# ScalarE copies a fold placed behind the experts, the second batch's scores get a fourth bank, the first batch's exponential moves forward

## The edit

The fold's two transposes wait for the last hidden tile and so stand behind the experts; they write bank 5, ScalarE copies the result, TensorE multiplies, and ScalarE copies again. In TensorE's order this stands ahead of row 0's next values step. Row 1's scores get bank 7 as a fourth bank, its fourth unit (u == 3) waits until all of row 0's units are scaled, and a refill waits for one unit less. Row 0's two spare outputs share bank 4. In the router of row 0 the shift of the logits and their exponential come earlier; in the router of row 1 VectorE, not ScalarE, copies the transposed choice. STIR falls from 10 to 7; of the steps F in TensorE's order two go.

```diff
-WARM, KEEP, STIR = 24, 10, 10
+WARM, KEEP, STIR = 24, 10, 7
...
 TENSOR_ORDER = (
     "PAPPPAPAAPPAAWAAPAABAAABABAAAAAABAAAAKPAAPAAABBAABBAAABBABABBABBABABBABABBBBBBCABBBABBBBBBABBABKBBKB"
-    "KBWKKKKKKKKKKKKKKKKBKWBKKKKKKKKKKKKBWKKBKKKKKKKKKKKKKKKKKKKKKKKKKKKKKKKKKKKKKKKKKDCKKKCKCKKKKWWKKKKK"
-    "KKKKKKKCKKCKCKKCKKKKKKKCKKKCCKKKKKWCCKKKKCKKKKKKKKKFFFCCFFDCFDDCCCCFFFFDDDDCCDDDCDCCDDDDDCDDDCDDDCDD"
-    "DDDCDCDD"
+    "KBWKKKKKKKKKKKKKKKKBKWBKKKKKKKKKKKKBWKKBKKKKKKKKKKKKKKKKKKKKKKKKKKKKKKKKKKKKKKKKKDCKKKCKCKKKKWKKKKKK"
+    "KKKKKKCKKCKCKKCKKKKKKKCKKKCCKKKKKCCKKKKCKKKKKKKKKWFFFWCCFFDCFDDCCCCFFDDDDCCDDDCDCCDDDDDCDDDCDDDCDDDD"
+    "DCDCDD"
 )
...
-    "CCKKCKKBKKCCKKCKKCCKKKKKCKCCCKKCKKCWWKKKKKKKKKKKKWKKKKKCKCCKDDDCCCCCDDDDDDDDDCCDCDCCDCDDDCCCDCDDDDDD"
-    "DDCCCCDCCDDDDCCCCDDDDDDDDCDCDDD"
+    "CCKKCKKBKKCCKKCKKCCKKKKKCKCCCKKCKKCWKKKKKKKKKKKKKKKKKCKCCKDDDCCCCCDDDDDDDDDCCDCDCCDCDDDCCCDCDDDDDDDD"
+    "CCCCDCCDDDDCCCCDDDDDDDCDDCDDDD"
...
-    "KKKKKBKKKKKKCCKCKKKKKKKCKKCKKKKCKKCKCKKCKCKKCCKKKCCDCCDDCCCDDCDCCDDDDDDDDDDDDCDDDDCDDCCDDCDCDDD"
+    "KKKKKBKKKKKKCCKCKKKKKKKCKKCKKKKCKKCKCKKCKCKKCCKKKWCWWCDCCDDCCCDDCDCCDDDDDDDDDDDDCDDDDCDDCCDCDDCDD"
 )
...
-        wog_t = [y_nt[i][:, 0:P] for i in range(B)]
+        wog_t = y_nt[1]
         spent = late_at["w_o0"].start
-        wof = [late[:, spent + i * FFN1:spent + (i + 1) * FFN1] for i in range(B)]
+        wofs = late[:, spent:spent + B * FFN1].rearrange("p (i c) -> p i c", i=B)
...
-        RINGS = [[[bank[0], bank[1], bank[5], bank[6]], SCORE[0]], [SCORE[1], [bank[2], bank[5], bank[6]]]]
+        RINGS = [[[bank[0], bank[1], bank[5], bank[6]], SCORE[0]], [SCORE[1], [bank[2], bank[5], bank[6], bank[7]]]]
...
-        EXTRA = [[bank[7], bank[4]], bank[5:7]]
+        EXTRA = [[bank[4][:, 0:T], bank[4][:, T:2 * T]], [bank[5], bank[6]]]
...
-            if i == 0:
-                act_exp(act, i)
-            else:
-                act_drt(act, i)
-            yield
-            if i == 0:
-                act_drt(act, i)
-            else:
-                act_exp(act, i)
...
             act.wait_ge(*lg4_shifted(i, 1))
             act.wait_ge(*pjinv_ready(i, 1))
             for t in range(NT):
                 last = act.activation(ex4[i][:, t, :], lg4[i][:, t, :], ACT.Exp, scale=pj_inv[i][:, t:t + 1],
                                       accum_out=st4[i][:, 3, t:t + 1])
             last.then_inc(exp4_ready.of(i), 1)
+            if i == 0:
+                yield
+                act.wait_ge(*drt_done(i, 1))
+                act.activation(dr_t[i][:, :], SCORE[i][0][0:RTOT, 0:T], ACT.Copy).then_inc(drt_ready.of(i), 1)
...
+        def act_weights(act):
+
+            yield
+            act.wait_ge(prep["wof_pe"], 1)
+            act.activation(wog_t[:, :], bank[5][:, 0:T], ACT.Copy).then_inc(prep["wof"], 1)
+            yield
+            act.wait_ge(prep["wof_pe"], 2)
+            act.activation(wofs, bank[5][:, :].rearrange("p (i c) -> p i c", i=B)[:, :, 0:FFN1], ACT.Copy)\
+                .then_inc(prep["wof"], 1)
...
+            if n == 1 and i == B - 1:
+
+                pe.wait_ge(prep["wof"], 2)
...
-                    pe.wait_ge(*scaled(i, u - 2))
+                    pe.wait_ge(*scaled(i, u - ring + 1))
+            elif i == 1 and n == 1 and u == 3:
+
+                pe.wait_ge(*scaled(0, NU))
...
-                pe.wait_ge(prep["wof"], 2)
+                pe.wait_ge(prep["fold"], 2 * B)
...
+            pe.wait_ge(*hidden_ready(B - 1, NCH))
             for i in range(B):
-                last = pe.transpose(WOGT[i], w_og[i][:, :], identf[:, :])
+                last = pe.transpose(bank[5][:, i * P:(i + 1) * P], w_og[i][:, :], identf[:, :])
             last.then_inc(prep["wof_pe"], 1)
...
             pe.wait_ge(prep["wof"], 1)
             for i in range(B):
-                last = pe.matmul(WOF[i], wog_t[i], w_fold[i][:, :], start=i == 0, stop=i == 1, skip_group_check=True)
+                last = pe.matmul(bank[5][:, i * T:i * T + FFN1], wog_t[:, i * P:(i + 1) * P], w_fold[i][:, :],
+                                 start=i == 0, stop=i == 1, skip_group_check=True)
             last.then_inc(prep["wof_pe"], 1)
...
+            if i == 0:
+                dve_shift(dve, i, four)
+                yield
...
-            for t in range(NT):
-                last = dve.tensor_scalar(lg4[i][:, t, :], four[:, t, :], st4[i][:, 0, t:t + 1], None, ALU.subtract)
-            last.then_inc(lg4_shifted.of(i), 1)
-            yield
+            if i:
+                dve_shift(dve, i, four)
+                yield
+                dve.wait_ge(*drt_done(i, 1))
+                dve.tensor_copy(dr_t[i][:, :], SCORE[i][0][0:RTOT, 0:T]).then_inc(drt_ready.of(i), 1)
+                yield
...
+        def dve_shift(dve, i, four):
+
+            for t in range(NT):
+                last = dve.tensor_scalar(lg4[i][:, t, :], four[:, t, :], st4[i][:, 0, t:t + 1], None, ALU.subtract)
+            last.then_inc(lg4_shifted.of(i), 1)
...
-            yield
-            dve.wait_ge(prep["wof_pe"], 1)
-            for i in range(B):
-                dve.wait_ge(*logits_done(i, 1))
-                last = dve.tensor_copy(wog_t[i], WOGT[i])
-            last.then_inc(prep["wof"], 1)
-            yield
-            dve.wait_ge(prep["wof_pe"], 2)
-            for i in range(B):
-                last = dve.tensor_copy(wof[i], WOF[i])
-            last.then_inc(prep["wof"], 1)
```

More of the change, by code:

```diff
@@ L245, in build @@
         w_upg = [w_qkv0[0:RTOT, P + FFN1:2 * P + FFN1], w_up1]
-        wog_t = [y_nt[i][:, 0:P] for i in range(B)]
+        wog_t = y_nt[1]
         spent = late_at["w_o0"].start
-        wof = [late[:, spent + i * FFN1:spent + (i + 1) * FFN1] for i in range(B)]
+        wofs = late[:, spent:spent + B * FFN1].rearrange("p (i c) -> p i c", i=B)
+        wof = [wofs[:, i, :] for i in range(B)]
         x_bt = [h2[i][:, :, :].rearrange("p t c -> p (t c)") for i in range(B)]
@@ L289, in build @@
         BROW, MEAN = bank[4][:, 0:FFN1], bank[4][:, T:T + FFN1]
-        WOGT = [bank[4][:, i * P:(i + 1) * P] for i in range(B)]
-        WOF = [bank[4][:, i * T:i * T + FFN1] for i in range(B)]
         loads = {n: sem("ld_" + n) for n in ("first", "early", "late", "mod", "mod_rest", "wd30", "wd31", "wd32", "gu0", "gu1",
@@ L700, in _ @@
                                       "A": act_a(act, 0), "B": act_a(act, 1), "K": act_k(act),
-                                      "C": act_c(act, 0), "D": act_c(act, 1)})
+                                      "C": act_c(act, 0), "D": act_c(act, 1), "W": act_weights(act)})
         def pe_turn(pe, i, s):
@@ L868, in pe_gather @@
                 for t in range(NT):
-                    last = pe.transpose(EXTRA[i][0][:, t * P:(t + 1) * P], x_b[i][:, t, :], identf[:, :])
+                    pe.transpose(EXTRA[i][0][:, t * P:(t + 1) * P], x_b[i][:, t, :], identf[:, :])
+                for t in range(NT):
+                    last = pe.matmul(EXTRA[i][1][:, t * P:(t + 1) * P], identf[:, :], x_b[i][:, t, :], start=t == 0,
+                                     stop=False, skip_group_check=True)
                 last.then_inc(xbt_done.of(i), 1)
-                for t in range(NT):
-                    pe.matmul(EXTRA[i][1][:, t * P:(t + 1) * P], identf[:, :], x_b[i][:, t, :], start=t == 0,
-                              stop=False, skip_group_check=True)
             yield
```

## What the kernel has to compute

```python
x = x + ga * L0_attention(h)            # softmax, causal, 16 heads
x = x + gb * L0_experts(h)              # 8 experts, top 2, 128 -> 512 -> 128
x = x + ga * L1_attention(h)            # second layer
    num = 0.5 * (1.0 + scores * rsqrt(1.0 + scores * scores))
    probs = num / (sum(num) + eps)
    out = (probs @ v) @ w_out.T
h = layernorm(x) * (1 + cb) + sb
x = x + gb * L1_ffn(h)
    base = x @ W.T
    proj = l2norm(x @ Wp.T + bp); logits = proj @ l2norm(sim) * exp(temp)
    lw = softmax(logits); keep the top one
    res = sum_r ret[r] * ((x @ Wd[r].T) @ Wu[r].T)
    return base + res
```

## Where the time went without the edit

| what | value |
|---|---|
| median of 3 runs | 220.85 us (218.63 to 221.23) |
| the profiled execution's own time | 219.35 us |
| its span, slowest core (core 3) | 217.6 us |
| spans of the 8 cores | 215.0 to 217.6 us |
| TensorE busy | 188.1 us (86%) |
| VectorE busy | 143.3 us (66%) |
| ScalarE busy | 112.2 us (52%) |
| TensorE busy, 120 to 158 us | 38.00 of 38.00 us |
| TensorE busy, 172 to 180 us, granted clock | 7.94 of 8.00 us, 0.80 |
| ScalarE busy, 190 to 200 us | 8.60 of 10.00 us |

### Its profile

The page is one execution under the profiler, slowest core; times in us unless marked ns, Lnnn a source line. Parts: engine busy times, 40 slices in busy tenths (PEclk is TensorE's granted clock), DMA queues, the critical chain, the costliest instruction groups (busy, mean ns, idle before and its releaser), DMA issues.

```text
span 217.6 us, 4486 instructions; the slowest of 8 cores (215.0 to 217.6 us)
## 1 busy us (share of the span) xinstructions
PE 188.1 (86%) x1711; PEld 152.6 (70%) x1711; DVE 143.3 (66%) x440; ACT 112.2 (52%) x256; POOL 67.6 (31%) x91
## 2 busy tenths in 40 slices
PE   7687597599859999999999999999999598787864
PEld 5573564367535678999998999999998256354652
DVE  0235689968794378975357684759445769875874
ACT  2013754378117662235432334263787468889583
POOL 8801599703526600117301010000000551334300
PEclk9999589999996999999999999999999789999995
DMA  5999303101510500001200000000000000000001
GB/s 91 291 308 357 136 2 96 53 0 48 146 29 22 148 0 0 5 0 27 72 0 3 0 3 2 2 3 0 3 0 0 0 3 0 3 0 5 2 0 48
DMA packets 4853, 10.37 MB, mean 48 GB/s; under 512 B 608, under 2 KB 2016, under 8 KB 4704
## 3 DMA queue, kind: packets, MB, share of 16 engines
q1 hardware_dynamic: 4832, 10.09, 15.6%
HBM read 9.83 MB, written 0.26 MB: 46 GB/s over the span
## 4 chain that ended last, share of the span: by engine, by line
PE 63%; DVE 19%; ACT 7%; DMA 4%; issue 3%; SPq 2%; POOL 1%; ACTq 0%; DVEq 0%
PE bank L977 13%; PE bank L954 7%; PE bank L955 7%; PE bank L956 7%; DMA x_in<-in_L_attn_x 4%; DVE negmax L1297 4%; PE bank L718 4%; PE bank L846 3%; DVE probs L1458 3%; PE bank L795 2%; PE bank L738 2%; PE bank L863 2%; PE bank L849 1%; PE bank L799 1%; ACT w_down L603 1%
## 5 line engine op out<-in xcount | busy, mean ns | idle before, releaser
L669 ACT ACTIVATE silu_g<-bank 128x256 f32<-128x256 f32 x64 | 24.5, 386 | 41.8 <-PE bank L956 38.9
L954 PE MATMUL bank<-tt_hi,gu_hi 128*128 128x256 f32 x128 | 39.4, 308 | 0.6 <-DVE hidden L1412 0.5
L1412 DVE TENSOR_TENSOR hidden<-silu_g,bank 128x256 f32<-128x256 f32 x64 | 26.0, 417 | 20.7 <-ACT silu_g L669 20.4
L955 PE MATMUL bank<-tt_lo,gu_hi 128*128 128x256 f32 x128 | 35.8, 279 | 0.0
L956 PE MATMUL bank<-tt_hi,gu_lo 128*128 128x256 f32 x128 | 35.7, 279 | 0.0
L977 PE MATMUL bank<-w_down,hidden 128*128 128x128 f32 x256 | 34.4, 276 | 0.2
L977 PEld LDWEIGHTS bank<-w_down,hidden 128*128 128x128 f32 x256 | 31.3, 191 | 0.8 <-issue 0.5
L451 POOL TENSOR_SCALAR_AFFINE_SELECT probs<-probs 128x256 f32<-128x256 f32 (+1 forms) x24 | 13.1, 553 | 59.1 <-DVE probs L1458 59.1
L504 POOL TENSOR_TENSOR gu_lo<-ratio,gu_hi 128x512 fp32r<-128x512 f32 x16 | 20.2, 1277 | 24.6 <-ACT gu_hi L676 24.4
L954 PEld LDWEIGHTS bank<-tt_hi,gu_hi 128*128 128x128 f32 x128 | 24.2, 189 | 1.8 <-issue 1.2
L955 PEld LDWEIGHTS bank<-tt_lo,gu_hi 128*128 128x128 f32 x128 | 24.2, 189 | 0.2
(11 more groups left out here) (261 smaller groups left out, 393.0 us busy)
## 6 DMA issues: line engine op xcount, KB each, us to landing
ratio<-in_gu SPq DMA_DIRECT2D x16, 256.0 KB, 2.7
w_down<-in_L_ffn_down_proj SPq DMA_DIRECT2D x1, 2048.0 KB, 18.0
probs<-in_wd SPq DMA_DIRECT2D x3, 512.0 KB, 7.6
late<-in_late SPq DMA_DIRECT2D x1, 679.5 KB, 11.5
ratio<-in_wmod_b SPq DMA_DIRECT2D x1, 640.0 KB, 13.1
x_in<-in_L_attn_x SPq DMA_DIRECT2D x2, 128.0 KB, 8.0
out<-x_a SPq DMA_DIRECT2D x2, 128.0 KB, 1.9
ratio<-in_wmod_a SPq DMA_DIRECT2D x1, 128.0 KB, 6.2
```

Source lines behind the costliest of these rows:

```text
L669: act.activation(silu_g[:, c % 2, :], GU[i][c % len(GU[i])][:, 0:T], ACT.Silu).then_inc(silu_done.of(i), 1)
L954: pe.matmul(dst, gu_hi[:, n, c, :], tt_hi[i][:, :], start=True, stop=False, skip_group_check=True)
L955: pe.matmul(dst, gu_hi[:, n, c, :], tt_lo[i][:, :], start=False, stop=False, skip_group_check=True)
L1412: dve.tensor_tensor(hidden[:, (i * NCH + c) % HIDDEN, :], silu_g[:, c % 2, :], GU[i][c % len(GU[i])][:, T:2 * T], ALU.mult).then_inc(hidde ...
```

## On the chip

Change in run time: +1.1%.

| kernel | median | range | runs |
|---|---|---|---|
| before | 220.17 us | 218.45 to 221.48 | 13 |
| changed | 222.6 us | 221.05 to 225.32 | 13 |

The ratio of changed to before is 1.0111, with a 95% interval of 1.0077 to 1.0144. The two slowest runs of the changed kernel, 224.73 and 225.32 us, were in a slower state in which some cores show a lower clock, and the ratio leaves them out. The profiled execution of the changed kernel took 223.12 us; its slowest core, core 2, has a span of 221.4 us, against 217.6 us before.

A forecast was written before the change was run, and what follows sets the result against it. The prediction took TensorE as the bound among the experts, 38.00 of 38.00 us busy. Gains of 0.3, 0.4 and 0.3 us sum to 1.0 us, giving 219.8 us, between 217.6 and 221.5 us.

The forecast's parts named there:

- a sum of three gains: Whole kernel: 0.3 us net from moving the fold, 0.4 us from the fourth bank, 0.3 us at the end; 1.0 us together.
- the reading of the fourth bank: Row 1's scores: the bank frees scores that waited for VectorE, but ScalarE is the limit; 0.4 us gain at most.
- Experts, 0.9 us shorter: Experts on TensorE: fold's products (0.66 us) and two transposes (estimated 0.25 us) leave the stretch, ending it some 0.9 us earlier.
- 0.65 us lost behind the experts: Behind the experts: products and constant matmuls follow ScalarE's copy, so row 0's values start 0.65 us later; net gain 0.3 us.
- End, 0.3 us: Kernel's end: earlier exponential starts row 1's table load sooner, the choice's copy leaves ScalarE; 0.3 us gain together.
- The strongest way to slower: Row 1's start: granted clock stays low, work from 180 to 190 us partly at half clock; about 223 us.

## Review

### Why the prediction was wrong

The prediction was 219.8 us, within 217.6 and 221.5 us, by a sum of three gains worth 1.0 us. Measured were 222.6 us against 220.17 us: 1.1% slower.

**The main cause is one wait that became tighter.** Row 0's late score units may refill a PSUM bank once an earlier unit is scaled, that is, once VectorE has multiplied it. The change wrote that condition by the length of the row's list of banks. The list of row 0 has two banks, but its late units use three, so unit 10 (counted from zero) now waits for unit 8, not for unit 7. Unit 8's multiply stands on VectorE behind seven groups of row 1's steps. TensorE stood about 3.65 us at that unit, with row 1's spread (32 small transposes that lay out row 1's queries and keys) queued behind it. With that condition put back, and all else of the change kept, the kernel took 218.23 us (ratio to before 0.9852). With that condition tightened alone in the kernel before, it took 225.7 us (ratio 1.0188, 1.0108 to 1.0268).

The Trainium skill, in "TensorE: Matmul & The Clock Gate", section "Architectural detail: the array is 16× 32×32, not 1× 128×128", has VectorE and ScalarE as strict FIFO, each working in the order in which its instructions come. This trace agrees: ScalarE's pair of roots for units 8 and 9 began at 180.96 us and took 1.14 us, so unit 8's was there at about 181.5 us (an estimate, half of the pair), but its multiply began at 183.35 us, right behind the steps ahead of it in VectorE's order.

**How the wait becomes 3.7 us of time.** Take a core of the kernel with the wait put back and one of the changed kernel, with the same clock up to there. Unit 10 goes 11.1 us behind the last expert product, against 14.9 us, 3.8 us later. The spread starts at 13.95 against 16.16 us, 2.2 us later, as TensorE had 1.60 us to spare there. It ends at 15.90 against 19.59 us, 3.7 us later: after the idle wait its 32 matmuls took 3.43 us and not 1.95 us, at a granted clock of 0.70 of full speed from 186 to 190 us. Without the idle matmuls between unit and spread the spread started 1.0 us earlier but took up to 3.62 us, and the time stayed at 222.66 us.

**The step that failed** is the reading of the fourth bank: "frees scores that waited for VectorE", at most 0.4 us of gain and no cost. That holds for row 1. The same rewritten line also sets row 0's wait, and the prediction put nothing down for row 0; there it costs about 3.65 us of waiting, and the time is 222.6 us with it and 218.23 us without it.

Point by point, the rest of the sum:

- Experts, 0.9 us shorter by taking the fold out: right. It is 0.85 us (30.47 to 29.62 us from the last column mean to the last product, on every core).
- 0.65 us lost behind the experts, as the products and the constant matmuls stand behind ScalarE's copy: right for the start of row 0's values, wrong for what follows. The waiting of 2.17 us was there, and where the clock stayed full the values started 4.74 us behind the experts, against 4.09 us before: 0.65 us later. But the prediction carried this in full to the start of row 1's second layer, and that came at 6.63 us, 0.8 us earlier than the 7.4 to 7.6 us of most cores before; where the clock fell to half it came at 8.2 us, 0.75 us later. The difference is the clock: before, part of this stretch ran at half clock, and 8 idle matmuls took 1.60 to 1.92 us there, against 1.04 us where the clock stayed full. With the fold alone moved the kernel took 219.7 us (ratio 0.9947, 0.9901 to 0.9992).
- Fourth bank for row 1, at most 0.4 us: right. From row 0's gather (the transposes that bring the attention's output back) to row 1's it takes 14.35 us with four banks and 14.75 us with three, on every core of the kernels that have them.
- End, 0.3 us from an earlier exponential and a copy moved to VectorE: wrong, it is nothing. From row 1's gather to the last multiply it took 8.78 us with these parts and 8.74 us without, and 9.30 against 9.18 us on cores with a lower clock. Row 1's table load did start earlier, but ScalarE's copy of the attention's output moved back, for two reasons. The two spare outputs' signal now comes after four more matmuls, so the copy ahead of it starts later, and the early exponential stands between. First ScalarE's timeline with the new end, from the changed kernel with row 0's wait put back (core 0, gather at 201.94 us); second the one with the old end, from the kernel with the fold alone moved (core 1, gather at 205.22 us):

```profile
203.74 0.38 ACT L616 ACTIVATE h<-bank 128x256 f32<-128x256 f32 x1 [0.57 <-PE bank L873]
204.02 0.29 ACT L638 ACTIVATE raw<-raw 128x4 f32<-128x4 f32 x1
...
204.58 0.37 ACT L562 ACTIVATE y_nt<-bank 128x256 f32<-128x256 f32 x1
204.97 1.28 ACT L622 ACT_TABLE_LOAD   x1
```

```profile
206.57 0.38 ACT L616 ACTIVATE h<-bank 128x256 f32<-128x256 f32 x1 [0.21 <-PE bank L881]
207.41 0.38 ACT L562 ACTIVATE y_nt<-bank 128x256 f32<-128x256 f32 x1 [0.46 <-PE bank L889]
207.79 0.30 ACT L655 ACTIVATE raw<-raw 128x4 f32<-128x4 f32 x1
...
208.48 1.28 ACT L622 ACT_TABLE_LOAD   x1
```

  Counted from the gather, the table load comes at 3.03 and no longer at 3.26 us, but the copy (y_nt) at 2.64 and no longer at 2.19 us, and the statistics hang on the copy.

- The strongest way to slower, 223 us by a clock that stays low for row 1's start with fewer stir matmuls: its time was near by luck. Half-clock work was part of the loss, but it came behind a wait of about 3.65 us that the prediction had not seen, not from the stir that was left out. With the wait put back the stir stayed at its lower number, and the kernel was the fastest of all.

What stays open: the kernel with the wait put back is 1.5% faster than before, by an interval of 0.8 to 2.2%. The distances account for 0.85 us in the experts, 0.4 us by the fourth bank and up to 0.8 us where the clock stayed full, some 0.9%; no run split the rest. Part of it may be the clock at the end: from row 1's gather to the last multiply five of eight cores took 8.78 us there, where six of eight took 9.18 us before.

### What to carry to other kernels

When a wait's count is rewritten as a formula over a list's length, put in the numbers for every user of the line: here one list was shorter than the number of banks that its units really turned over, and the wait became stricter than the data need. An engine that takes its work in order turns one early wait into a wait of all that is queued behind it, so ask of each tightened condition not what the unit loses but what stands behind it, and where the awaited step stands in its own engine's order. Fillers that were free beside a wait are part of the chain as soon as the wait moves ahead of them.

### What the runs showed of the hardware

- The same program on eight cores fell into two forms at the same place. After the same idle 2.17 us the granted clock stayed at 1.00, or was 0.63 over 4 us, that is, part of them at 1.2 GHz and not 2.4 GHz; the constant matmuls took 0.86 us, or up to 1.49 us, and all that followed was 1.6 us later. The fall met 2, 3, 4 and 5 of 8 cores in four kernels with this stretch. The Trainium skill, in "TensorE: Matmul & The Clock Gate", section "Part 1: The HAM clock gate", gives 1.2 GHz and 2.4 GHz as the levels of this gate, and says that the same kernel measures different numbers of slow matmuls at its start from run to run. The traces agree as to the two levels; that the number differs they show in the middle of a kernel, and between the cores of one execution.
- After TensorE had stood idle for about 3.65 us, the clock's fall did not always show at once. In the changed kernel the score unit right behind ran in 0.39 us on seven of eight cores, and the fall came within the next 2 us of work; in the kernel before with the wait alone tightened it took 0.61 us on all eight. Matmuls behind such a wait can therefore be slow even where the first one looks healthy: 32 of them took 3.43 us against 1.95 us.
